# Another order for the opening of a sparse graph-attention kernel: weights carried once, counts and one-hots ahead of the low folded weights, a narrow bias product, dummy products

### What is the reference?

```python
h = relu(layernorm(x))                         # x (8, 1024, 64) float32, one graph per core
q, k, v = h @ Wq + bq, h @ Wk + bk, h @ Wv + bv
# adj (8, 1024, 1024) int32 is both mask and edge kind
scores = einsum('bmhd,bnhd->bhmn', q, k) / 8 + edge_bias[adj]    # 8 heads of 64
scores = where(adj > 0, leaky_relu(scores, 0.2), -1e9)
out = einsum('bhmn,bnhd->bmhd', softmax(scores), v)
return x + out.reshape(8, 1024, 512) @ Wp + bp
```

### Which lines change?

- Wq and Wk travel once per channel and no longer twice; a VectorE copy doubles Wq in the chip. The first weights transfer falls from 516 to 266 KB (520 floats for each of 128 rows).
- Adjacency tile 0 comes as two transfers, by query and by key; the second weights, adjacency tiles 1 and 2, the residual x and the store of the stack wait for named events. Later tiles are asked for two steps sooner.
- Every engine's opening is put in another order: layer norm, transposition, count, rank and the four marks of tile 0 stand ahead of the folds' low parts.
- The queries' bias is made by 4 products with an 8-column stationary side, then one transposition, in place of 4 products with 2 moving columns.
- The output constants, the second beta product and the beta sums move into steps 0 and 1.
- 28 dummy products warm up in place of 11, 3 stand between count and rank, and 2 in each of the steps 0 to 3.
- The check of the edge kinds runs a little later in the loop.

```diff
-WARM_UP = 11
+WARM_UP = 28
 BLOCKS = TILES // 2
 
 
-WQ, WK = 0, HP * P
-BQ = WK + HP * (P + 1)
+WQ, WK = 0, HP * D
+BQ = WK + HP * (D + 1)
...
+        bq_wide = sb("bq_wide", [P, HP, H], F32, fast)
+        bias_rows_sb = sb("bias_rows_sb", [H, 2, D], F32, fast)
...
-        LOAD = -13
-        COUNT, RANK, CHECK, ONEHOT, MASK, KEYS = -10, -8, -3, -7, -3, -4
+        LOAD = -15
+        COUNT, RANK, CHECK, ONEHOT, MASK, KEYS = -10, -8, -1, -7, -3, -4
...
+            sp.wait_ge(wts_in, 16)
+            sp.wait_ge(adj_in[0], 16)
+            sp.wait_ge(by_key_in, 16)
             sp.dma_start(wts[:, WV:W_COLS], weights[:, WV:W_COLS]).then_inc(values_in, 16)
-            sp.dma_start(x_res[:, :, :, :], x_by_half).then_inc(x_res_in, 16)
 
             def step(s):
                 n = block_of(s, PROJECT)
@@ -824,14 +831,18 @@
 
             for s in range(FIRST, LAST):
                 step(s)
-                if s == FIRST:
+                if s == 0:
+                    sp.wait_ge(scores_ready, 1)
+                    sp.dma_start(x_res[:, :, :, :], x_by_half).then_inc(x_res_in, 16)
+                if s == 2:
                     sp.wait_ge(stack_copied, 2)
+                    sp.wait_ge(scores_ready, 4)
...
-            load_adj(0)
+            pool.dma_start(adj_bf[:, 0, 0], adj_both[0][:, 0]).then_inc(adj_in[0], 16)
+            pool.dma_start(adj_bf[:, 0, 1], adj_both[0][:, 1]).then_inc(by_key_in, 16)
...
-            for t in range(1, 3):
-                load_adj(t)
...
+            pool.wait_ge(wts_in, 16)
+            load_adj(1)
+            pool.wait_ge(by_key_in, 16)
+            load_adj(2)
...
                 for c in range(HP):
-                    last = pe.matmul(bias_bank[:, 2 * c:2 * c + 2], wk_twice[:, c, :], bq_two[:, c, :], start=True, stop=True)
-                last.then_inc(fold_ready, 1)
+                    last = pe.matmul(bias_rows_bank, bq_wide[:, c, :], wk_bias[:, c, 0:D], start=(c == 0), stop=(c == HP - 1))
+                last.then_inc(bias_by_head, 1)
+
+            def turn_bias():
+
+                pe.wait_ge(bias_by_head_copied, 1)
+                pe.transpose(bias_bank, bias_rows_sb[:, :, :].rearrange("p z d -> p (z d)"), ident[0:H, 0:H]).then_inc(fold_ready, 1)
...
-                pe.wait_ge(q_split, 6)
+                use("turn", mean_ready, 1)
...
+                if t == 0:
+                    pe.wait_ge(by_key_in, 16)
...
-                    pe.wait_ge(folded, 3)
+                    pe.wait_ge(folded, 2)
...
-                    pe.wait_ge(folded, 1)
+                    pe.wait_ge(folded, 3)
...
-                if s == -2:
-                    fold_output()
...
+                if s == 1:
+                    fold_output()
...
-                if s == -1:
+                if s == 1:
                     fill_beta(1)
+                if 0 <= s < 4:
+
+                    keep_warm(2, turned_bank)
...
-            pe.wait_ge(wts_in, 16)
-            fold_scores()
-            pe.wait_ge(groups_ready, 1)
-            pe.wait_ge(consts_ready, 6)
-            count(0)
-            fold_bias()
-            rank(0)
 
             pe.wait_ge(ident_ready, 1)
             pe.wait_ge(h_lo, 2)
@@ -1227,22 +1240,30 @@
             for k in range(TILES):
                 last = pe.transpose(misc[:, :].bitcast(F16)[:, P * k:P * k + P], h_nl[:, k, :], ident_16[:, :])
             last.then_inc(h_turned, 1)
-            gather_masks(0)
-            count(1)
+            pe.wait_ge(groups_ready, 1)
+            pe.wait_ge(consts_ready, 6)
+            count(0)
+            keep_warm(3, t_bank)
+            rank(0)
+            pe.wait_ge(wq_doubled, 1)
+            fold_scores()
+            fold_bias()
             for f in range(2):
                 gather_keys(0, f)
-            for c in range(HP):
+            gather_masks(0)
+            turn_bias()
+            for c in range(2):
                 fill_q(0, c)
-                if c == 0:
-                    rank(1)
+            count(1)
+            for c in range(2, HP):
+                fill_q(0, c)
+            rank(1)
             fold_constants()
             for f in range(2, 4):
                 gather_keys(0, f)
             fill_beta(0)
             fill_q(1, 0)
             for s in range(FIRST, LAST):
-                if s == 0:
-                    pe.wait_ge(heads_ready, 1)
...
-            high_weights(0)
-            high_weights(1)
             act.wait_ge(h_turned, 1)
             for j in range(2):
                 nc.scalar.activation(h_stack[:, M // 2 * j:M // 2 * j + M // 2],
                                      misc[:, :].bitcast(F16)[:, M // 2 * j:M // 2 * j + M // 2],
                                      ACT.Copy, scale=UNIT).then_inc(stack_copied, 1)
-            copy_masks(0)
+            high_weights(0)
+            high_weights(1)
             for f in range(2):
                 copy_keys(0, f)
+            copy_masks(0)
+            act.wait_ge(folded, 3)
...
-                if s == -1:
+                if s == 1:
                     dve.wait_ge(col_sums, 1)
                     nc.vector.tensor_copy(out_const[:, :], out_const_bank).then_inc(folded, 1)
                     nc.vector.tensor_scalar(mean_rep[:, :], sums_of_h[:, 0:1].to_broadcast([P, P]), UNIT, None, ALU.mult)\
                         .then_inc(mean_ready, 1)
+                if s == 0:
+                    dve.wait_ge(heads_begun, 3)
+                    nc.vector.tensor_reduce(head_rows[:, :], same_h[:, :], AX_X, ALU.add).then_inc(heads_ready, 1)
+                    dve.wait_ge(heads_ready, 1)
+                    pick_beta(0)
+                    sum_beta(0)
...
-            dve.wait_ge(bq_zero, 1)
-            dve.wait_ge(wts_in, 16)
-            for a, rows in enumerate(both):
-                nc.vector.tensor_copy(bq_two[rows, :, a], bq_col[rows, :]).then_inc(bq_ready, 1)
             nc.vector.tensor_tensor(both_halves[:, :], ident[:, D:P], ident[:, 0:D], ALU.add)
+            nc.vector.tensor_scalar(bqk[:, :], ident[:, 0:H], 0.0, None, ALU.mult).then_inc(heads_begun, 1)
             dve.wait_ge(std_ready, 1)
             nc.vector.reciprocal(row_rstd, row_std).then_inc(rstd_ready, 1)
             dve.wait_ge(rstd_ready, 1)
@@ -1672,42 +1697,46 @@
                 nc.vector.scalar_tensor_tensor(x_rows[:, tiles, :], x_rows[:, tiles, :], 0.0,
                                                row_rstd[:, tiles].unsqueeze(2).to_broadcast([P, MT, D]),
                                                ALU.max, ALU.mult).then_inc(h_ready, 1)
-            nc.vector.tensor_scalar(bqk[:, :], ident[:, 0:H], 0.0, None, ALU.mult).then_inc(heads_begun, 1)
+            for part, tiles in enumerate(halves):
+                dve.wait_ge(h_hi, part + 1)
+                nc.vector.scalar_tensor_tensor(h_nl[:, tiles, D:P], h_nl[:, tiles, 0:D], -1.0, x_rows[:, tiles, :], ALU.mult, ALU.add)\
+                    .then_inc(h_lo, 1)
+            dve.wait_ge(bq_zero, 1)
+            dve.wait_ge(wts_in, 16)
+            nc.vector.tensor_copy(wq_twice[:, :, :].rearrange("p c (z d) -> p c z d", z=2),
+                                  wq.unsqueeze(2).to_broadcast([P, HP, 2, D])).then_inc(wq_doubled, 1)
+            for a, rows in enumerate(both):
+                nc.vector.tensor_copy(bq_wide[rows].rearrange("p c h -> p (c h)")[:, a:HP * H:H + 2], bq_col[rows, :])\
+                    .then_inc(bq_ready, 1)
             dve.wait_ge(heads_begun, 2)
             for a, rows in enumerate(both):
                 nc.vector.scalar_tensor_tensor(bqk[rows, :].rearrange("p (c a) -> p a c", a=2)[:, a], bq_col[rows, :], QSCALE,
                                                bk_col[rows, :], ALU.mult, ALU.mult).then_inc(bias_products, 1)
-            for part, tiles in enumerate(halves):
-                dve.wait_ge(h_hi, part + 1)
-                nc.vector.scalar_tensor_tensor(h_nl[:, tiles, D:P], h_nl[:, tiles, 0:D], -1.0, x_rows[:, tiles, :], ALU.mult, ALU.add)\
-                    .then_inc(h_lo, 1)
             dve.wait_ge(consts_ready, 6)
             count_used(0)
             take_ranks(0)
-            for f in range(3):
+            for f in range(4):
                 mark(0, f)
+            low_weights(0)
+            dve.wait_ge(bias_by_head, 1)
+            nc.vector.tensor_copy(bias_rows_sb[:, :, :], bias_rows_bank.unsqueeze(1).to_broadcast([H, 2, D]))\
+                .then_inc(bias_by_head_copied, 1)
+            low_weights(1)
 
             dve.wait_ge(fold_ready, 2)
             nc.vector.tensor_scalar(q_bias[:, :], bias_bank, QSCALE, None, ALU.mult)
             nc.vector.tensor_scalar(q_bias_lo[:, :], bias_bank, QSCALE * UNIT, None, ALU.mult).then_inc(folded, 1)
-            mark(0, 3)
-            for a in range(2):
-                low_weights(a)
+            low_q(0)
+            low_q(1)
             count_used(1)
+            low_q(2)
             take_ranks(1)
             for f in range(2):
                 mark(1, f)
```

(61 more changed lines are left out.)

### Where does the old version spend its time?

One profiled execution on the slowest core, in us unless ns is written; L12 is line 12 of the kernel. 1 busy time (PEld: TensorE's weight loads), 2 busy tenths in 40 slices (PEclk: granted clock), 3 DMA queues, 4 the chain that ended last, 5 costly groups with the idle time before them and its releaser, 6 DMA issues.

```text
span 146.6 us, 4092 instructions; the slowest of 8 cores (143.0 to 146.6 us)
## 1 busy us (share of the span) xinstructions
PE 125.8 (86%) x1349; PEld 112.5 (77%) x1349; DVE 116.4 (79%) x476; ACT 95.9 (65%) x266; POOL 86.8 (59%) x157
## 2 busy tenths in 40 slices
PE   7606979995988698999978999999999999999950
PEld 2106859884967687999868989999999999999650
DVE  1706478996999999998999888899989798997510
ACT  3333368995898368978958298889929976425400
POOL 6910101397886989898988977687852734541000
PEclk9999999999999999999999999999999999999995
DMA  5799940035042007200520270000000000000001
GB/s 87 137 176 198 205 164 7 0 44 106 0 89 60 0 0 104 46 0 4 88 55 4 19 129 22 0 0 4 2 8 17 0 2 0 4 5 18 2 12 26
DMA packets 3086, 6.77 MB, mean 46 GB/s; under 512 B 1266, under 2 KB 1522, under 8 KB 3058
## 3 DMA queue, kind: packets, MB, share of 16 engines
q0 software_dynamic: 1152, 4.19, 17.1%
q1 hardware_dynamic: 1906, 2.24, 6.3%
HBM read 9.84 MB, written 0.79 MB: 72 GB/s over the span
## 4 chain that ended last, share of the span: by engine, by line
PE 44%; DVE 25%; DMA 11%; issue 7%; POOL 5%; ACT 3%; SPq 1%; DVEq 0%; POOLq 0%
PE bank L1137 12%; DMA wts<-weights 7%; DVE w L1482 6%; PE bank L1120 6%; DMA adj_bf<-adj_both 4%; DVE onehot L1446 4%; PE bank L1156 4%; DVE w L1511 4%; PE bank L1027 3%; PE bank L1058 2%; PE bank L1092 2%; PE bank L1144 2%; PE bank L1090 2%; PE bank L1093 2%; POOL a_line L880 2%
## 5 line engine op out<-in xcount | busy, mean ns | idle before, releaser
L880 POOL TENSOR_SCALAR a_line<-w,a_bias 128x256 f32<-128x256 f32 x64 | 35.6, 556 | 21.7 <-DVE a_bias L1615 16.7
L1137 PE MATMUL bank<-nat_sb,pt 128*128 128x65 f32 x256 | 34.0, 276 | 2.4 <-DVE o_norm L1504 2.3
L1511 DVE SCALAR_TENSOR_TENSOR w<-w,shift,a_line 128x256 f32<-128x256 f32 x64 | 34.1, 536 | 0.6 <-POOL a_line L880 0.6
L1137 PEld LDWEIGHTS bank<-nat_sb,pt 128*128 128x128 f32 x256 | 31.1, 192 | 2.9 <-issue 2.8
L1482 DVE TENSOR_SCALAR_CACHE_REDUCE w<-bank 128x256 f32<-128x256 f32 x64 | 24.3, 416 | 1.6 <-PE bank L1093 1.5
L1092 PE MATMUL bank<-t_sb,q_hi 128*128 128x256 f32 x64 | 23.2, 365 | 0.0
L1284 ACT ACTIVATE t_sb<-bank 128x512 fp32r<-128x512 f32 x32 | 19.2, 608 | 5.6 <-PE bank L1110 5.5
L1321 ACT ACTIVATE pt<-bank 128x512 f32<-128x512 f32 x32 | 19.1, 598 | 5.3 <-PE bank L1120 5.2
L903 POOL TENSOR_TENSOR q_lo<-q_full,q_hi 128x256 fp32r<-128x256 f32 x24 | 18.7, 781 | 2.0
L1120 PE MATMUL bank<-ident,w 128*128 128x128 f32 x128 | 19.6, 275 | 0.0
L1093 PE MATMUL bank<-t_sb,q_lo 128*128 128x256 f32 x64 | 17.8, 279 | 0.0
(11 more groups left out here) (138 smaller groups left out, 263.0 us busy)
## 6 DMA issues: line engine op xcount, KB each, us to landing
adj_bf<-adj_both POOLq DMA_DIRECT2D x8, 512.0 KB, 6.9
wts<-weights SPq DMA_DIRECT2D x1, 516.0 KB, 10.4
stack_store<-h_stack SPq DMA_DIRECT2D x1, 512.0 KB, 2.6
wts<-weights SPq DMA_DIRECT2D x1, 386.0 KB, 13.8
x_rows<-x_by_tile SPq DMA_DIRECT2D x2, 128.0 KB, 3.1
x_res<-x_by_half SPq DMA_DIRECT2D x1, 256.0 KB, 17.0
out<-out_sb SPq DMA_DIRECT2D x8, 32.0 KB
rows_sb<-bias_rows SPq DMA_DIRECT2D x1, 0.4 KB
```

Source lines behind the costliest of these rows:

```text
L880: nc.gpsimd.tensor_scalar(a_line[:, i % 4, :], w[:, i, :], 5.0, a_bias[:, i:i + 1], ALU.mult, ALU.add)\
L1137: last = pe.matmul(sums_bank(p)[:, u, :], pt[:, p % 2, u, k, :], nat_sb[:, p // PPT % 2, group(p, u), k, :], start=(k == 0), stop=(k == 1))
L1511: nc.vector.scalar_tensor_tensor(w[:, i, :], w[:, i, :], shift[:, i:i + 1], a_line[:, i % 4, :], ALU.add, ALU.max).then_inc(y_ready, 1)
```

### How fast was the old version?

| what | us |
|---|---|
| median of 3 runs | 147.46 |
| the profiled execution | 148.39 |
| its span on core 6, the slowest | 146.6 |
| spans of cores 0 to 7 | 146.5, 143.0, 144.4, 143.1, 144.4, 146.5, 146.6, 145.8 |
| busy on core 6: PE, DVE, ACT, POOL | 125.8, 116.4, 95.9, 86.8 |
| core 6, ACT square root of the layer norm (L1385): start, length | 6.92, 0.21 |
| core 6, 0 to 12 us: PE and DVE busy | 4.87, 3.42 |
| core 6, 12 to 22 us: PE and DVE busy | 8.60, 6.62 |
| core 6, 22 to 30 us: PE and DVE busy | 8.00, 7.54 |
| core 6, 30 to 37 us: PE and DVE busy | 5.16, 5.51 |
| core 6, 37 to 50 us: PE and DVE busy | 10.92, 12.77 |

### Did it help?

The edit saved 2.5% of the run time.

The kernel after took 143.47 us (median of 4 runs, 143.37 to 144.53) against 147.40 for the kernel before beside it: a ratio of 0.9747, 95% interval 0.9698 to 0.9795, so 3.9 us by the medians and 2.5% by the ratio. Ratios and intervals here are taken over fast runs and are not quotients of the medians beside them. In the profiled execution the slowest core is again core 6, with a span of 141.6 us in place of 146.6; all cores lie between 139.4 and 141.6, where before they lay between 143.0 and 146.6.

A forecast was written before the change was run, and what follows sets the result against it. Transfers and short steps were taken to bound the kernel until the first scores, then VectorE. Opening 5 us gained, ramp's adjacency transfer up to 1, charges about 1.5 against: net 4.5 us, so 143.0 us, range 140.8 to 145.6.

The forecast's parts named there:

- Counts near 11 us, by way of the layer norm: Opening: from the square root at 7.1 us, reciprocal and scaling 1 us, copies 2, transposition 1, so counts start near 11.
- First q product near 16 us in place of 21.06: End of the opening: after counts to ranks, marks, low weights and bias, first q product near 16 us, 5 us gained.
- marks and low weights: Opening, after the ranks: four marks 1.5 us, low weights and bias 2.3 us, ahead of the first q product.
- An earlier opening comes through whole: Opening to end: cores 1 and 6 before, at 26.47 and 29.11 us, had spans 143.0 and 146.6, so the end follows.
- The adjacency transfer of the ramp, up to 1 us: Ramp: a 6.19 us transfer, stalling TensorE 1.8 us, is issued two steps sooner, worth up to 1 us.
- Charges of 1.5 us in the ramp: Ramp: eight dummies, moved output fold and beta work, VectorE's doubling copy and later adjacency tile 1 cost about 1.5 us.
- The rival, 148.5 us: Opening and ramp: late adjacency tile 1 holds TensorE, 28 dummies run until 13 us: 148.5 us; slower was given 0.07.
- Fewer bytes of weights: Opening transfers: the change carries 266 KB instead of 516 KB ahead of the counts.

### Why the forecast of 143.0 us came out

The forecast of 143.0 us (140.8 to 145.6) met 143.47, with one large term missing from its sum. The main cause of the 2.5% is that on the slowest core the opening no longer stands for transfers, and TensorE, kept busy by dummy products until real work arrives, goes through most of it at 2.4 GHz: from the first count to the first q product 5.05 us pass, and 6.8 with 11 dummies. Data in time and dummies are both needed, as each loses most of the gain when it is taken away; the new order of the engines was never taken away alone, so its share isn't shown:

| kernel | us | ratio to before |
|---|---|---|
| before | 147.40 to 147.78 | 1 |
| before, 28 dummies for 11, nothing else | 147.62 | 0.9954 (0.992 to 0.9988) |
| new order and transfers, 11 dummies | 146.55 | 0.9896 (0.9843 to 0.9949) |
| new order and dummies, transfers of before | 147.57 | 1.0009 (0.9971 to 1.0047) |
| the same with the weights carried once | 146.11 | 0.9889 (0.9799 to 0.998) |
| all of it | 143.47 | 0.9747 (0.9698 to 0.9795) |
| all of it but the eight dummies of the ramp | 143.21 | 0.966 (0.9607 to 0.9713) |

Point by point:

- **Counts near 11 us, by way of the layer norm: held.** The sum from the square root (reciprocal and scaling 1 us, copies and low parts 2, transposition 1) gave 11; core 6 counts at 10.47. It took for granted that adjacency tile 0 is there by then, and on all eight cores it was. That isn't the order's doing: with the transfers of before the counts waited for it until 11.0 to 12.7 us, and the kernel took 147.57 us.
- **First q product near 16 us in place of 21.06: held, at 15.52.** From the first count to it 5.05 us pass on core 6. With 11 dummies it was 6.8 us, because the 16 folds take 2.89 us at 1.2 GHz in place of 1.60.
- **The step that failed: TensorE's level, 1.2 or 2.4 GHz, had no term.** Dummy products stood in the forecast only as a cost of the ramp, and as a risk, if 28 of them ran at 0.43 us each until 13 us. They changed to 0.21 us each at 7.0 us and ended at 10.2. They carry the larger part: with the 11 of before put back into the finished kernel it took 146.55 us, a ratio of 0.9896 in place of 0.9747, so 1.5 of the 2.5% hang on them. Timed beside it, the finished kernel without the eight dummies of the ramp, so with those of the opening alone, took 143.21 us. That the sum came out right without this term is luck in part: it counted VectorE's marks and low weights, which end at 15.56 us, and TensorE's folds, bias products and gathers beside them end at 15.10 at the upper level and so hide. At the lower level, with 11 dummies, those of core 7 ended at 17.80 us, and the first q product stood behind them.
- **An earlier opening comes through whole: held in the sum, not on the way.** On core 6 the first scores are taken 4.70 us earlier and the span ends 5.0 us earlier, but in between the lead is 1.77 us at pair 2 and 3.54 at pair 13; 1.5 us come behind that, and no run says from what. That 4.7 and 5.0 agree so well is luck. The forecast read the rule from cores 6 and 1 of the kernel before, whose openings lie 2.64 us apart and whose spans 3.6, so there too the end moved by more than the opening. Over the eight cores of the two profiled executions the first scores came 3.6 us earlier on average and the ends 4.2. The kernel's time fell by 3.9, as it goes by whichever core is slowest in each run.
- **The adjacency transfer of the ramp, up to 1 us: right in kind, too small in size.** It ended TensorE's wait at 35.35 us before, and waits of 0.4 to 2.0 us stood there on all eight cores. Asked for two steps sooner, it stops TensorE on none, and between pairs 2 and 4 of the scores core 6 wins back 1.8 us. Core 6 before:

```profile
35.35 0.35 PE L1005 MATMUL bank<-groups,adj_bf 128*128 128x8 bf16 x8 [1.63 <-DMA adj_bf<-adj_both]
```

- **Charges of 1.5 us in the ramp: too small.** The output constants and the second beta product now run between the scores of pairs 1 and 2, 2.58 us of TensorE with two dummy products (28.01 to 30.60 us on core 6), and VectorE waits for TensorE. Before, they stood ahead of the first scores (26.29 to 28.55 us), so part of the lead of 4.70 us was work put off. It is down to 1.77 two pairs later: the moved work and the dummies cost 2.9 us there, and 1.1 net of the stall by pair 4. VectorE's timeline in the kernel after:

```profile
31.56 0.42 DVE L1504 TENSOR_SCALAR_CACHE_REDUCE w<-bank 128x256 f32<-128x256 f32 x1 [1.48 <-PE bank L1114]
```

- **The rival, 148.5 us, didn't come.** It had adjacency tile 1, asked for late, hold TensorE, and slow dummies run until 13 us. The count of tile 1 follows the q products of core 6 at 16.55 us without a wait, and the dummies ended at 10.2.
- **Fewer bytes of weights:** the forecast set 266 KB against 516 KB; both counted as the profile does it is 260 against 516. Their benefit isn't only that the weights come earlier for the folds. With the transfers queued as before and 516 KB, the first counts waited for adjacency tile 0 on all eight cores and started at 11.0 to 12.7 us; with 260 KB they started at 10.4 to 11.3 on seven cores and at 12.6 on the eighth.

What stays open: the share of the new order; the shares of splitting tile 0 and of holding back the later transfers; what brings the last 1.5 us of core 6 behind pair 13 (the moved check of the edge kinds and the earlier transfers of later tiles are untested); and whether the eight dummies of the ramp cost time (without them 143.21 us, ratio 0.966, intervals overlapping).

### What carries over to other kernels?

Before counting what a transfer or a dummy product costs, look at the spacing of equal products in the opening: if it is twice what it is later, the engine works at its lower level, and a wait of one or two microseconds can cost more than itself. Price a wait on every core and not on the one shown: with the old queueing and 260 KB of weights one core ended at 144.7 us and the execution took 146.44, while the other seven, at 139.5 to 141.7, had reached the spans of the finished kernel. And try parts together: dummies alone gave 0.5%, order and transfers 1.0%, order and dummies nothing, and all three 2.5%.

### What was not expected of the hardware?

The first weights reached the eight cores of the kernel before between 7.8 and 12.7 us (start of the folds), for the same program and bytes; its first scores were taken between 26.9 and 30.1 us. The first of these spreads, 4.9 us, is larger than the gain of 3.9.

A wait of much the same length let the clock fall on one core and not on another: with the transfers of before in the kernel after, cores 2 and 3 stood 1.31 and 1.46 us for adjacency tile 0, and their folds took 2.89 and 1.60 us. The three cores that kept the level had stood 0.52 to 1.82 us in one piece, so the length of one wait doesn't sort them.

The kernel after still has a stretch at the lower level. Windows of core 6 (us; busy and count of PE, PEld, DVE, ACT, POOL; granted clock, DMA share, GB/s):

```profile
18.00:20.00 2.00, 0.19 (x1) 0.10 (x1) 2.00 (x10) 1.36 (x4) 0.00 (x0) 1.00 0.94 135
20.00:22.00 2.00, 1.79 (x9) 1.58 (x10) 1.78 (x8) 0.41 (x1) 0.00 (x0) 0.65 0.64 127
22.00:24.00 2.00, 2.00 (x16) 1.65 (x16) 0.13 (x2) 1.47 (x4) 0.00 (x0) 0.50 0.01 4
```

TensorE is busy for 0.19 of 2 us while it waits for VectorE, which takes the low parts of q and the counts of tile 1, and then the granted clock is 0.65 and 0.50 (1.2 GHz), with q products 0.21 us apart in place of 0.12. Core 7 of the same execution has a mean granted clock of 0.995 and took its first scores 13.1 us behind its first count, core 6, at 0.982, 14.5 us. An estimate from these two is that up to 1.4 us lie there; no run takes this stretch away alone.
